# Layernorm statistics on ScalarE for most units, a reordered head, and other PSUM banks for the last unit's feed-forward

## The chip, the core and the metric

The kernel runs on one core of a Trainium2 chip. Its engines run side by side, each through its own instructions in the order of the program, and meet through semaphores: TensorE (PE in the profile; its weight loads are PEld), VectorE (DVE), ScalarE (ACT), GpSimd (POOL), and SyncE (SP), which issues the DMAs. The metric is the device time of one execution in microseconds; less is better.

## What is computed

A decoder layer on `x` of 4 x 256 x 256 in float32, in three parts with a residual each. First a state space model: layernorm, a projection to 2 x 512 channels, quantization, a causal convolution of 4 taps, silu, a projection to dt, B and C, softplus, a scan over time with 16 states for each of 512 channels, a gate, a Walsh-Hadamard transform and a projection. Then attention probabilities of a context, applied to a layernorm. Last a mixture of 8 experts (two per token) as LoRA around a shared feed-forward network.

```python
def _layernorm(x, axis=-1, eps=1e-05):
    m = jnp.mean(x, axis=axis, keepdims=True)
    v = jnp.var(x, axis=axis, keepdims=True)
    return (x - m) / jnp.sqrt(v + eps)
...
        dt = jax.nn.softplus(jnp.einsum('blr,dr->bld', dt_in, W_dt) + dt_bias)
...
        def step(h, inp):
            dt_t, u_t, B_t, C_t = inp
            dA = jnp.exp(dt_t[..., None] * A)
            h = dA * h + (dt_t * u_t)[..., None] * B_t[:, None, :]
            return (h, jnp.einsum('bdn,bn->bd', h, C_t))
...
        y = ys.transpose(1, 2, 0) + D[:, None] * u
        y = y * jax.nn.silu(z)
        y = fwht(y.transpose(0, 2, 1))
...
    x = x + _L0_attn_ref(_layernorm(x, axis=-1), ...)
    x = x + _L0_xattn_ref(ctx_512, ctx_512, mask_SxS2_bk1, mask_BxS2_bf0, _layernorm(x, axis=-1), ...)
    x = x + _L0_ffn_ref(_layernorm(x, axis=-1), ...)
```

## The kernel before

Channels lie on the 128 partitions in 4 tiles. A batch is a **front** (`f0` to `f3`: everything up to dt, B, C and the gate), a stretch of the **scan**, and a **rest** (the output projection `o_`, the attention `a_`, the third layernorm `n_`, the routing `g_`, the feed-forward `ffn_`, `p_` and `e_`). Batches 0 to 2 have one rest each (units 0 to 2); batch 3 is cut in two halves of time, units 3 and 4.

The scan has 128 steps, 32 a batch. For each step ScalarE makes the decays in one of two PSUM banks (`decays`, L1019), POOL the input (`scan_input`, L1212, ring of 3), VectorE scans (`scan`, L1461), TensorE turns the states (`turn_h`, L651), and VectorE adds them, weighed, to `acc` (`weigh`, L1472; the first state of each goes over ScalarE, L1029). `decays` of step k waits for the scan of step k-2.

The order of everything is written out by hand. Each engine runs over the same beats (8 a scan step; the loop begins at beat -288), and the tables `AT`, `AT_F0` to `AT_F3` and `AT_R0` to `AT_R4` say at which age each piece comes in that engine's program. The age of front b is beat - 256 b + 768, so the first beat is age 480 of front 0 and 224 of front 1; `AT` counts from the first beat. The ages of a unit count from its place in the scan. Within a beat the rests come before the fronts, and a front's pieces come in the order of its function `front`. A beat is no time: an engine takes its pieces in this order as soon as their semaphores allow, and whatever stands behind a waiting piece waits too.

Layernorm statistics are `norm_stats` (L1392 and L1395) on VectorE, called by `f_stats`, `a_stats` and `n_stats`; POOL makes the reciprocal root (`rstd`, `norm_scale`, L1179 to L1191) and ScalarE applies it (`norm`, L902).

In the head of front 0 eight PSUM banks serve for stages: `f_proj_z` 1 and `f_conv` 0 share `ffn_ps[1]`, the dt products use `r_ps` and `ffn_ps[0]`, `take` makes TensorE wait for a bank's readers. There also the Walsh-Hadamard transform is folded into the output weights: `hadamard4` on POOL (L1197 to L1201), `hadamard_out` on TensorE (L561) and ScalarE (L896). `rank_turn` (L734) needs the large load `ffn`. The feed-forward of every unit goes through two banks, `ffn_ps`: `ffn_base` (L765), `ffn_lora` (L779), activations on ScalarE (L1100, L1103), `ffn_gate` on VectorE (L1610), `ffn_pair` on POOL (L1246 to L1254), then `ffn_ranks` (L790), `ffn_down` (L803), `ffn_down_lora` (L811) and `e_out` (L1628).

## Time and profile before

| | us |
|---|---|
| median of 3 runs | 416.14 (415.66 to 417.71) |
| the profiled execution, whole | 416.82 |
| its span in the profile | 415.0 |
| busy: TensorE, VectorE, POOL, ScalarE | 344.2, 348.9, 281.9, 253.0 |
| first scan starts, last scan ends | 39.53, 350.20 |

The busy shares (83%, 84%, 68%, 61% of the span) are means over stages with different limits: VectorE is busy over 9 tenths of nearly every slice between a tenth and three quarters of the span, and 1 to 2 tenths of the last three, where TensorE is the full one. So the profile is best read stage by stage. A line such as L1392 stands for all calls of a helper. The duration of an instruction overlaps a little with its neighbour's, so the distance between starts says what an instruction takes of its engine. Matmul rows are merged: x8 is eight matmuls.

### The profile page before, as it was taken

Reading aid. Unit: us, or ns where it says so; the run is one execution under the profiler, and the core shown is the slowest. Engines: PE = TensorE matmul, PEld = TensorE weight load, DVE = VectorE, ACT = ScalarE, POOL = GpSimd, SP = SyncE. Lnnn points to the kernel's source line nnn. Section 1 sums busy time; section 2 is a strip of 40 time slices with the busy share of each in tenths; the row PEclk is TensorE's granted clock in tenths of the full one; section 3 lists DMA queues with packets and bytes.
Section 4 is the critical chain, followed back from the end, with each engine's and each line's share of the span. In section 5 each row is a group of like instructions: output and inputs, shape, how many; then the busy total and the mean of one; then the engine's idle time right before and its main releaser. Section 6 shows DMA issues by size and latency. Waiting matters only on the chain. (4 is left out here: it accounts for less than half of the span.)

```text
span 415.0 us, 6681 instructions
## 1 busy us (share of the span) xinstructions
PE 344.2 (83%) x1850; PEld 269.9 (65%) x1850; DVE 348.9 (84%) x584; ACT 253.0 (61%) x650; POOL 281.9 (68%) x360
## 2 busy tenths in 40 slices
PE   6886876386777788799979988788899999999986
PEld 3764644264455576488866766676658787688885
DVE  7944899999999999999999999899979989655221
ACT  3759878656654466788754695776664773205131
POOL 1703676476576475689997664799988899726564
PEclk9997988558689598989999997999989999999999
DMA  7921011111002111010102010110100000000000
GB/s 280 408 103 49 27 51 27 51 53 51 25 0 57 46 28 51 1 25 28 28 25 61 18 37 29 39 50 8 47 28 25 26 2 1 2 0 28 1 14 13
DMA packets 12500, 19.13 MB, mean 46 GB/s; under 512 B 1072, under 2 KB 8688, under 8 KB 12208
## 3 DMA queue, kind: packets, MB, share of 16 engines
q1 hardware_dynamic: 12464, 18.71, 13.8%
q8 instruction: 15, 0.25, 0.2%
q14 instruction: 21, 0.17, 0.1%
HBM read 17.59 MB, written 1.11 MB: 45 GB/s over the span
## 5 line engine op out<-in xcount | busy, mean ns | idle before, releaser
L1212 POOL TENSOR_TENSOR bu<-b_rep,dtu 128x512 f32<-128x512 f32 x128 | 162.7, 1277 | 82.6 <-DVE h L1461 63.5
L1019 ACT ACTIVATE decay<-dt,small 128x255 f32<-128x255 f32 (+1 forms) x320 | 122.6, 424 | 64.5 <-DVE h L1461 64.1
L1461 DVE TENSOR_TENSOR_SCAN h<-decay,bu 128x512 f32<-128x512 f32 x128 | 154.7, 1211 | 1.8 <-issue 0.9
L651 PE MATMUL h_t<-small,h 128*128 128x128 f32 x512 | 83.5, 297 | 36.8 <-DVE acc L1472 33.4
L651 PEld LDWEIGHTS h_t<-small,h 128*128 128x128 f32 x512 | 63.3, 152 | 56.8 <-DVE h L1461 31.5
L1472 DVE SCALAR_TENSOR_TENSOR acc<-h_t,c_t,acc 128x512 f32<-128x512 f32 x120 | 87.6, 730 | 4.6 <-PE h_t L651 4.3
L765 PE MATMUL work<-xf_t,ffn 128*128 128x256 f32 (+1 forms) x240 | 47.0, 340 | 1.2 <-ACT xf_t L1063 0.7
L1246 POOL TENSOR_TENSOR aw<-hg,h 128x256 f32<-128x256 f32 (+1 forms) x60 | 37.9, 637 | 9.8 <-DVE hg L1610 6.3
L765 PEld LDWEIGHTS work<-xf_t,ffn 128*128 128x128 f32 x240 | 37.9, 191 | 5.7 <-ACT xf_t L1063 1.3
L1610 DVE SCALAR_TENSOR_TENSOR hg<-ht,work 128x256 f32<-128x256 f32 (+1 forms) x60 | 21.4, 359 | 21.0 <-ACT h L1103 16.4
L582 PE MATMUL work<-xn_t,w_in 128*128 128x256 f32 x128 | 34.8, 425 | 4.6 <-DVE dt L1442 3.8
L1100 ACT ACTIVATE ht<-work 128x256 f32<-128x256 f32 (+1 forms) x60 | 20.1, 334 | 23.6 <-PE work L779 23.3
L582 PEld LDWEIGHTS work<-xn_t,w_in 128*128 128x128 f32 x128 | 26.6, 215 | 9.7 <-DVE dt L1442 4.3
L779 PE MATMUL work<-xad,ffn 128*128 128x256 f32 (+1 forms) x120 | 27.9, 358 | 4.7 <-DVE hg L1610 2.5
L779 PE MATMUL work<-xa,ffn 128*128 128x256 f32 (+1 forms) x120 | 25.5, 339 | 1.9 <-DVE xa L1593 1.9
L779 PEld LDWEIGHTS work<-xad,ffn 128*128 128x128 f32 x120 | 19.8, 199 | 8.1 <-issue 6.5
L790 PE MATMUL work<-aw,ffn 128*128 128x512 f32 (+1 forms) x60 | 23.6, 532 | 0.0
L803 PE MATMUL work<-ffn,aws 128*128 128x256 f32 x96 | 23.1, 380 | 0.0
L779 PEld LDWEIGHTS work<-xa,ffn 128*128 128x128 f32 x120 | 19.4, 191 | 4.0 <-DVE xa L1593 2.5
L1103 ACT ACTIVATE h<-work 128x256 f32<-128x256 f32 (+1 forms) x60 | 20.1, 335 | 0.9 <-POOL aw L1246 0.8
L601 PE MATMUL work<-q,conv_d 128*128 128x256 bf16 x126 | 18.3, 310 | 2.6 <-DVE dt_abs L1408 1.5
L1252 POOL TENSOR_TENSOR aws<-aw,e_rep 128x256 f32<-128x256 f32 (+1 forms) x30 | 18.6, 618 | 2.4
(161 smaller groups left out, 495.1 us busy)
## 6 DMA issues: line engine op xcount, KB each, us to landing
b_rep<-b_rows SPq DMA_DIRECT2D x32, 256.0 KB, 3.3
ffn<-in_ffn SPq DMA_DIRECT2D x1, 3912.0 KB, 14.0
x_t<-in_x SPq DMA_DIRECT2D x4, 256.0 KB, 3.4
w_in<-in_w_in SPq DMA_DIRECT2D x1, 1024.0 KB, 5.6
x_res<-in_x SPq DMA_DIRECT2D x4, 256.0 KB, 2.9
out<-x SPq DMA_DIRECT2D x3, 256.0 KB, 2.1
h<-in_w_x SPq DMA_DIRECT2D x1, 544.0 KB, 6.4
aw<-in_w_out SPq DMA_DIRECT2D x1, 512.0 KB, 7.5
```

Source lines behind the costliest of these rows:

```text
L582: last = mm(pair(bank, j), w_in[:, k, c * P:c * P + P], xn_t[:, k, :], start=(k == 0), stop=(k == DK - 1))
L651: last = turn(h_t[k % 2][:, c * P:c * P + P], h[:, (4 * g + c) % HRING, m * P:m * P + P], ident[:, :])
L765: mm(pair(bank, o)[:, cols], w[:, k, f * P:f * P + P], xf_t[:, k, cols], start=(k == 0 and o == 0), stop=False, skip_group_check=True)
L779: last = mm(pair(bank, o)[:, cols], lb[:, f * P:f * P + P], (xad if i else xa1)[:, o, cols], start=False, stop=True, skip_group_check=True)
L790: last = mm(pair(ffn_ps[0])[:, :, cols], la2[:, f, :], aw[:, f, :, cols], start=(f == 0), stop=(f == FT - 1))
L803: mm(pair(ffn_ps[1], a), aws[:, f, a * P:a * P + P], w2[:, f, :], start=(i == 0 and f == 0), stop=False, skip_group_check=True)
L1019: last = go(bank[:, j, 1:], dt[b % 2][:, c, cols][:, 1:], ACT.Exp, scale=a_log[:, c, n + j:n + j + 1])
L1212: made = tt(into, blocks_of(b_rep[:, g % BRING, :], blocks), dtu[b % 2][:, c:c + 1, cols].to_broadcast([P, blocks, cols.stop - cols.start] ...
L1246: tt(aw[:, f, i, cols], hg[:, j % 2, cols], h3[:, j % 2, cols], ALU.mult).then_inc(s["h_act"], 1)
L1461: ve.tensor_tensor_scan(h[:, k % HRING, :], decay[k % 2][:, :], bu[:, k % 3, :], 0.0, ALU.mult, ALU.add).then_inc(s["scanned"], 1)
L1472: stt(out=dst, in0=src, scalar=c, in1=dst, op0=ALU.mult, op1=ALU.add).then_inc(s["weighed"], 1)
L1610: stt(out=hg[:, j % 2, cols], in0=ht[:, j % 2, cols], scalar=1.0, in1=pair(ffn_ps[f % 2], 0)[:, cols], op0=ALU.add, op1=ALU.mult).then_inc ...
```

## The change

Statistics. For fronts 1 to 3 and units 0 to 2, `f_stats`, `a_stats` and `n_stats` leave VectorE and become `moments` on ScalarE: for each of the two tiles one pass that sums -x/256 into the place of the mean (so it is the mean negated), a wait for it, and one pass that sums the squares of x minus the mean. The passes' outputs go to scratch (`f_dev`, `a_dev`, `xf`). POOL then scales the sum of squares by 1/256 within the instruction that adds eps, and skips the negation. Front 0 and units 3 and 4 keep `norm_stats`.

Head. The pieces of front 0 and the set-up come in another order: `f_proj_z` 1 ahead of `f_conv`, both `f_xcopy` and `f_q` together behind front 1's statistics, `f_dtproj` straight behind `f_xproj`, `hadamard_out` on TensorE behind `f_proj_x` 0 and `f_proj_z` 0 of front 1 and on ScalarE at beat 280, `rank_turn` and `rank_copy` in the head, the masks before the convolution's sum. `hadamard4` waits for the split of `w_x` to be done. `f_split` copies dt before B and C. The Relu of front 0 becomes `f_pos` on VectorE.

Banks. The last unit's feed-forward uses the two decay banks and waits for all scans. Units 3 and 4 are interleaved on TensorE: unit 4's `ffn_base` begins when unit 3's last is issued, and unit 3's `ffn_down` and `ffn_ranks` come between unit 4's rounds.

Tables. All others are laid anew. Pieces of fronts 2 and 3 and of units 0 to 2 move mostly by a step or two; front 3's statistics move from age 476 to 200.

```diff
+FRONT_BY_ACT, REST_BY_ACT = range(1, BATCH), range(3)
...
-    "pe.rank_turn": (588,), "act.rank_copy": (584,), "act.split_wx": (0,), "act.split_wx_rest": (1,),
-    "dve.setup_wx_low": (2,), "dve.setup_weights": (0,), "dve.setup_masks": (5, 5, 5, 5), "pool.hadamard4": (0,),
-    "pe.hadamard_out": (2,), "act.hadamard_out": (8,), "dve.setup_conv": (0,), "dve.setup_wx": (1,),
+    "pe.rank_turn": (1,), "act.rank_copy": (6,), "act.split_wx": (0,), "act.split_wx_rest": (4,),
+    "dve.setup_wx_low": (3,), "dve.setup_weights": (0,), "dve.setup_masks": (2, 2, 2, 2), "pool.hadamard4": (0,),
+    "pe.hadamard_out": (3,), "act.hadamard_out": (568,), "dve.setup_conv": (0,), "dve.setup_wx": (1,),
...
-    "pe.f_proj_x": (480, 480), "pe.f_turn": (480,), "pe.f_conv": (481, 481), "pe.f_proj_z": (480, 481),
-    "pe.f_xproj": (482, 482), "pe.f_cturn": (484,), "pe.f_dtproj": (483, 484), "act.f_norm": (480,),
-    "act.f_xn_copy": (480,), "act.f_xcopy": (481, 483), "act.f_q": (481, 484), "act.f_tap": (482, 482, 485, 485),
-    "act.f_vtanh": (484, 487), "act.f_ztanh": (483, 487), "act.f_u": (486, 488), "act.f_split": (488,),
-    "act.f_ccopy": (491,), "act.f_abs": (489, 490), "act.f_exp": (489, 490), "act.f_softplus": (491,),
-    "dve.f_clip": (481, 482), "dve.f_conv": (483, 485), "dve.f_silu": (484, 485), "dve.f_uclip": (484, 485),
-    "dve.f_gate": (483, 485), "dve.f_dt": (486, 486), "dve.f_dtu": (486, 486), "pool.f_rstd": (480,),
-    "dve.f_stats": (480,), "sp.x_load": (580,), "sp.b_store": (692,),
+    "pe.f_proj_x": (480, 480), "pe.f_turn": (480,), "pe.f_conv": (481, 481), "pe.f_proj_z": (480, 480),
+    "pe.f_xproj": (482, 482), "pe.f_cturn": (483,), "pe.f_dtproj": (482, 482), "act.f_norm": (480,),
+    "act.f_xn_copy": (480,), "act.f_xcopy": (482, 482), "act.f_q": (482, 482), "act.f_tap": (483, 484, 484, 484),
+    "act.f_vtanh": (485, 486), "act.f_ztanh": (482, 482), "act.f_u": (486, 487), "act.f_split": (487,),
+    "act.f_ccopy": (488,), "act.f_abs": (487, 487), "act.f_exp": (487, 487), "act.f_softplus": (488,),
+    "dve.f_clip": (481, 481), "dve.f_conv": (483, 485), "dve.f_silu": (484, 486), "dve.f_uclip": (485, 486),
+    "dve.f_gate": (482, 482), "dve.f_pos": (486, 486), "dve.f_dt": (486, 486), "dve.f_dtu": (486, 486),
+    "pool.f_rstd": (480,), "dve.f_stats": (480,), "sp.x_load": (580,), "sp.b_store": (692,),
...
 AT_F1 = {
-    "sp.x_load": (684,), "sp.b_store": (672,), "pe.f_turn": (225,), "pe.f_proj_x": (228, 229),
-    "pe.f_conv": (229, 564), "pe.f_proj_z": (228, 229), "pe.f_xproj": (580, 580), "pe.f_cturn": (612,),
-    "pe.f_dtproj": (596, 620), "act.f_norm": (229,), "act.f_xn_copy": (231,), "act.f_xcopy": (512, 522),
+    "sp.x_load": (684,), "sp.b_store": (672,), "pe.f_turn": (225,), "pe.f_proj_x": (227, 228),
+    "pe.f_conv": (228, 564), "pe.f_proj_z": (227, 228), "pe.f_xproj": (580, 580), "pe.f_cturn": (612,),
+    "pe.f_dtproj": (596, 620), "act.f_norm": (227,), "act.f_xn_copy": (229,), "act.f_xcopy": (512, 528),
-    "act.f_exp": (600, 624), "act.f_softplus": (632,), "pool.f_rstd": (225,), "dve.f_stats": (226,),
+    "act.f_exp": (600, 624), "act.f_softplus": (632,), "pool.f_rstd": (224,), "act.f_stats": (225,),
...
 AT_R1 = {
...
+    "dve.o_skip": (328, 340), "dve.o_x1": (369,), "act.a_stats": (377,), "dve.a_gate": (377,), "dve.a_mask": (384,),
...
-        blank = sb("blank", [P, 512], BF16)
+        f_dev = sb("f_dev", [P, TT, D])
+        a_dev = sb("a_dev", [P, TT, D])
+        blank = f_dev[:, 0, :].bitcast(BF16)
...
+        def ffn_bank(u, i):
+
+            return decay[i] if u == UNITS - 1 else ffn_ps[i]
+
...
+                if u == UNITS - 1:
+                    pe.wait_ge(s["scanned"], STEP_ALL)
+                bank, n = ffn_bank(u, f % 2), 2 * FT * u + 4 * (f // 2) + f % 2 + 1
                 take(bank, ("h_copy", n), ("h_gate", n))
...
+            def moments(src, dev, mv, event, made, tiles):
+                for a in tiles:
+                    last = go(dev[:, a, :], src[:, a, :], ACT.Identity, scale=-1.0 / D, accum_out=mv[:, a, 0:1])
+                last.then_inc(event, 1)
+                act.wait_ge(event, made)
+                for a in tiles:
+                    last = go(dev[:, a, :], src[:, a, :], ACT.Square, bias=mv[:, a, 0:1], accum_out=mv[:, a, 1:2])
+                return last
+            def f_stats(b):
+                act.wait_ge(s["ld_xt"], 16 * (b + 1))
+                moments(x_t, f_dev, f_mv, s["f_mean"], b, range(TT)).then_inc(s["f_var"], 1)
+            def a_stats(u):
+                act.wait_ge(s["o_x1"], u + 1)
+                moments(x1, a_dev, a_mv, s["a_mean"], u + 1, unit(u)[1]).then_inc(s["a_var"], 1)
+            def n_stats(u):
+                b, tiles, cols, part = unit(u)
+                act.wait_ge(s["a_x2"], u + 1)
+                if u:
+                    act.wait_ge(s["n_turned"], before(u) + 1)
+                moments(x2[b % 2], xf, n_mv, s["n_mean"], u + 1, tiles).then_inc(s["n_var"], 1)
...
+                go(dt_in[:, :], pair(bank, 0), ACT.Copy, scale=QS).then_inc(s["f_dtin"], 1)
                 go(bc_t[:, :], pair(bank, 1)[0:2 * NS, :], ACT.Copy).then_inc(s["f_b"], 1)
-                go(dt_in[:, :], pair(bank, 0), ACT.Copy, scale=QS).then_inc(s["f_dtin"], 1)
...
-                for j in range(2):
+                for j in range(2) if b else ():
                     c = 2 * i + j
                     last = go(dt_pos[:, c, :], pair(front_bank(b, "dt", i), j), ACT.Relu, bias=dt_bias[:, c:c + 1])
-                last.then_inc(s["f_pos"], 1)
+                if b:
+                    last.then_inc(s["f_pos"], 1)
 
...
-            def rstd(rs, mv, scale, part):
+            def rstd(rs, mv, scale, part, summed):
+                n = D if summed else 1
                 count[0] += 1
-                ts(rs[:, part], mv[:, part, 1], EPS, scale, ALU.add, ALU.mult).then_inc(s["eps_added"], 1)
+                ts(rs[:, part], mv[:, part, 1], n * EPS, scale / n, ALU.add, ALU.mult).then_inc(s["eps_added"], 1)
                 pool.wait_ge(s["eps_added"], count[0])
                 return tt(rs[:, part], rs[:, part], minus_half[:, part], ALU.pow)
 
             made = [0]
 
-            def norm_scale(rs, nb, mv, part):
+            def norm_scale(rs, nb, mv, part, summed):
+                if summed:
+                    made[0] += 1
+                    rstd(rs, mv, 1.0, part, True).then_inc(s["rs_made"], 1)
+                    pool.wait_ge(s["rs_made"], made[0])
+                    return tt(nb[:, part], mv[:, part, 0], rs[:, part], ALU.mult)
                 made[0] += 2
                 ts(nb[:, part], mv[:, part, 0], -1.0, None, ALU.mult).then_inc(s["rs_made"], 1)
-                rstd(rs, mv, 1.0, part).then_inc(s["rs_made"], 1)
+                rstd(rs, mv, 1.0, part, False).then_inc(s["rs_made"], 1)
                 pool.wait_ge(s["rs_made"], made[0])
                 return tt(nb[:, part], nb[:, part], rs[:, part], ALU.mult)
 
             def hadamard4():
 
                 pool.wait_ge(s["ld_out"], 16)
...
+            def f_pos(b, i):
+                dve.wait_ge(s["f_abs"], 2 * b + i + 1)
+                dve.wait_ge(s["f_u"], 2 * b + 2)
+                for j in range(2):
+                    c = 2 * i + j
+                    last = ts(dt_pos[:, c, :], pair(front_bank(b, "dt", i), j), dt_bias[:, c:c + 1], 0.0, ALU.add,
+                              ALU.max)
+                last.then_inc(s["f_pos"], 1)
...
-                               op0=ALU.subtract, op1=ALU.mult)
+                               op0=ALU.add if u in REST_BY_ACT else ALU.subtract, op1=ALU.mult)
...
```

## Rows read from the trace of the kernel before

**Rows 1.** Busy time by stage: PE, PEld, DVE, ACT, POOL, clock, DMA share, GB/s.
```profile
11.98:23.87 11.89, 8.63 (x59) 7.10 (x58) 10.47 (x18) 10.46 (x19) 6.51 (x8) 1.00 0.93 371
39.53:304.30 264.77, 212.15 (x1107) 163.43 (x1107) 255.45 (x379) 181.68 (x444) 192.33 (x202) 0.87 0.12 35
304.30:350.20 45.90, 45.01 (x234) 36.16 (x233) 41.06 (x74) 28.86 (x94) 41.62 (x63) 0.99 0.04 13
350.20:412.90 62.70, 58.27 (x368) 49.20 (x366) 27.44 (x86) 16.57 (x67) 37.26 (x79) 1.00 0.02 7
180.00:220.00 40.00, 36.91 (x232) 32.21 (x230) 39.40 (x55) 29.97 (x71) 38.91 (x41) 1.00 0.07 21
36.50:43.20 6.70, 6.63 (x16) 4.99 (x16) 4.85 (x7) 6.46 (x12) 5.36 (x5) 0.55 0.01 2
```

**Rows 2.** Waits of DVE, 39.53 to 304.30: total us, times, longest.
```profile
DVE acc L1472 <- PE h_t L651: 1.8, 4, 1.0
...
DVE h L1461 <- ACT decay L1019: 0.3, 1, 0.3
```

**Rows 3.** Timeline of DVE, 132 to 134: start us, us, instruction.
```profile
132.75 0.72 DVE L1392 BATCH_NORM_STATS2 a_st<-x 128x6 f32<-128x256 f32 x2
133.50 0.25 DVE L1395 BATCH_NORM_AGGREGATE a_mv<-a_st 128x2 f32<-128x6 f32 x2
133.67 0.72 DVE L1472 SCALAR_TENSOR_TENSOR acc<-h_t,c_t,acc 128x512 f32<-128x512 f32 x1
```

**Rows 4.** Timeline of ACT, 140 to 142: an exponential with accumulated sum.
```profile
140.70 0.54 ACT L1045 ACTIVATE work<-work,a_nm,a_rs 128x256 f32<-128x256 f32 x1 [0.56 <-DVE a_nm L1519]
...
141.16 0.19 ACT L1045 ACTIVATION_READ_ACCUMULATOR work<-work,a_nm,a_rs 128x1 f32 x1
...
141.70 0.20 ACT L1045 ACTIVATION_READ_ACCUMULATOR work<-work,a_nm,a_rs 128x1 f32 x1
```

**Rows 5.** Timelines of ACT and DVE, 101 to 104.
```profile
101.28 0.87 ACT L1019 ACTIVATE decay<-dt,small 128x255 f32<-128x255 f32 x2 [0.90 <-DVE h L1461]
...
101.73 1.21 DVE L1461 TENSOR_TENSOR_SCAN h<-decay,bu 128x512 f32<-128x512 f32 x1
...
103.50 1.21 DVE L1461 TENSOR_TENSOR_SCAN h<-decay,bu 128x512 f32<-128x512 f32 x1
```

**Rows 6.** Loads of x_t and ffn: issues, and time to landing.
```profile
8.17 0.38 SPq L475 DMA_DIRECT2D x_t<-in_x  x1
...
10.32 0.43 SPq L470 DMA_DIRECT2D ffn<-in_ffn  x1
...
DMA to landing us min/median/max: 2.7/3.4/3.7
...
ffn<-in_ffn SPq DMA_DIRECT2D x1, 3912.0 KB, 14.0
```

**Rows 7.** Timeline of ACT in the head.
```profile
11.98 0.72 ACT L920 ACTIVATE dt_abs<-dt_abs,magic 128x512 f32<-128x512 f32 x1 [2.03 <-DVE dt_abs L1408]
...
23.15 0.72 ACT L952 ACTIVATE u<-v,magic 128x512 bf16<-128x512 f32 x1
...
32.39 0.87 ACT L981 ACTIVATE v<-work,small 128x256 f32<-128x256 f32 x2
...
33.89 1.28 ACT L994 ACT_TABLE_LOAD   x1
```

**Rows 8.** Timelines of PE and DVE, 14 to 44.
```profile
14.18 2.14 PE L601 MATMUL work<-q,conv_d 128*128 128x256 bf16 x18
...
18.05 2.13 PE L601 MATMUL h_t<-q,conv_d 128*128 128x256 bf16 x18 [1.74 <-ACT q L927]
...
26.83 1.99 PE L561 MATMUL work<-aw,had 128*128 128x256 f32 x8
...
43.22 0.69 DVE L1408 TENSOR_SCALAR dt_abs<-work 128x512 f32<-128x512 f32 x1 [0.83 <-PE work L582]
```

**Rows 9.** Timeline of PE in unit 4's FFN: one of four such waits.
```profile
397.31 0.68 PE L779 MATMUL work<-xad,ffn 128*128 128x128 f32 x4 [0.56 <-ACT h L1103]
```

More of the change, by code:

```diff
@@ L93 @@
-    "act.f_u": (584, 624), "dve.f_stats": (408,), "act.f_q": (464, 520), "sp.x_load": (480,),
-    "dve.f_silu": (548, 600), "sp.b_store": (696,), "pe.f_dtproj": (636, 724), "act.f_ztanh": (641, 680),
-    "dve.f_clip": (456, 512), "dve.f_dt": (736, 740), "pe.f_xproj": (628, 628), "act.f_norm": (416,),
-    "act.f_ccopy": (736,), "dve.f_conv": (528, 576), "dve.f_uclip": (577, 620),
+    "act.f_split": (624,), "act.f_softplus": (729,), "pe.f_proj_z": (636, 652), "act.f_xcopy": (472, 481),
+    "dve.f_dtu": (760, 760), "pe.f_turn": (436,), "act.f_exp": (680, 728), "act.f_vtanh": (488, 568),
@@ new lines @@
+    "act.f_abs": (664, 720), "pool.f_rstd": (428,), "act.f_tap": (480, 481, 488, 488), "pe.f_proj_x": (452, 468),
+    "act.f_xn_copy": (448,), "dve.f_gate": (644, 660), "pe.f_cturn": (668,), "pe.f_conv": (484, 548),
+    "act.f_u": (584, 584), "act.f_stats": (408,), "act.f_q": (472, 482), "sp.x_load": (480,),
+    "dve.f_silu": (496, 576), "sp.b_store": (696,), "pe.f_dtproj": (628, 716), "act.f_ztanh": (632, 656),
+    "dve.f_clip": (464, 476), "dve.f_dt": (740, 740), "pe.f_xproj": (612, 612), "act.f_norm": (432,),
@@ L97 @@
+    "act.f_ccopy": (672,), "dve.f_conv": (488, 568), "dve.f_uclip": (568, 580),
 }
 AT_F3 = {
[L100 to L103 removed]
@@ new lines @@
+    "pe.ffn_down_lora": (726,), "dve.a_x2": (372,), "pe.n_turn": (412,), "act.n_norm": (392,), "act.a_qk": (49,),
+    "pe.ffn_ranks": (588, 636, 636), "dve.g_hot": (436,), "sp.store": (784,), "dve.e_out": (728,), "pe.a_qk": (53,),
+    "sp.res_load": (296,), "dve.o_skip": (313, 320), "pe.g_logits": (421,), "act.n_copy": (409,),
+    "act.g_ecopy": (440,), "dve.g_select": (464,), "pe.g_turn_hot": (445,), "pe.g_turn_e": (436,),
+    "act.g_exp": (440,), "dve.o_x1": (344,), "act.a_stats": (352,), "dve.a_gate": (360,), "act.n_stats": (376,),
@@ L1105, in front @@
             def front(b, age):
+                for i in due("act.f_stats", age, f"f{b}"):
+                    f_stats(b)
                 for i in due("act.f_norm", age, f"f{b}"):
@@ L1135, in rest @@
                     a_qk(SEGMENTS[u][0])
+                for i in due("act.a_stats", age, f"r{u}"):
+                    a_stats(u)
                 for i in due("act.a_probs", age, f"r{u}"):
                     a_probs(u)
+                for i in due("act.n_stats", age, f"r{u}"):
+                    n_stats(u)
                 for i in due("act.n_norm", age, f"r{u}"):
@@ L1646, in front @@
                     f_gate(b, i)
+                for i in due("dve.f_pos", age, f"f{b}"):
+                    f_pos(b, i)
                 for i in due("dve.f_dt", age, f"f{b}"):
```

180 lines of the change are left out of this document (85 added, 95 removed).

## The prediction

> **What bounds the kernel now.** I read the busy time of each engine by stage first [rows 1], then what VectorE waits for in the middle stage [rows 2], then single instructions around the edits. Four stages show. In the head (to 39.53 us, the first scan) no engine is full: it is one dependent chain with ScalarE as its busiest part. From the first scan to 304.30 us VectorE is busy 255.45 of 264.77 us [rows 1]: it runs scan, weigh, scan, weigh and every other step waits its turn between them. Its longest wait there is 1.8 us in all, for a turn of `h` [rows 2], so it is the bound and each microsecond taken off it should shorten the stage. From 304.30 to 350.20 us TensorE is busy 45.01 of 45.90 us and VectorE 41.06 [rows 1]. From the last scan's end (350.20) to the end TensorE is busy 58.27 of 62.70 us [rows 1], the feed-forward (FFN) of units 2, 3 and 4 one after another. So from about 304 us on the end is set by when unit 2's FFN can start, plus TensorE's work from there; nothing of the change takes TensorE work away.
>
> **Statistics to ScalarE (fronts 1 to 3, `a_stats` and `n_stats` of units 0 to 2).** On VectorE one unit's statistics are two `bn_stats` (0.72 us for both) and two `bn_aggr` (0.25); from the start of the first to the start of the next instruction, 132.75 to 133.67 us, they take 0.92 us, 0.93 rounded with the other places [rows 3]. Nine sets leave VectorE. Front 1's runs in the head, where VectorE has room; it gives nothing. The other eight all lie in the full stage: 8 x 0.93 = **-7.4 us**. The later stages shift with them.
>
> What ScalarE gets instead: two passes over two tiles each. The nearest row is the exponential with an accumulated sum: 0.54 us and 0.19 us for reading the accumulator, and a pair of tiles runs from 140.70 to 141.90, 1.20 us [rows 4]. Two such pairs with a wait between them are 2.4 us a set, less perhaps 0.2 because the first pass has no column operand. ScalarE is busy 181.68 of 264.77 us in the middle stage [rows 1], so 8 x 2.4 = 19 us fit. The question is the burst. Decay banks are a ring of two. In the barest stretch the decay of step k+2 starts at 101.28, ScalarE having been idle 0.90 us, and is ready at 102.15 for a scan at 103.50 [rows 5]: slack 0.90 + 1.35 = 2.25 us for a burst of 2.4, so 0.1 to 0.2 us of stall a set where nothing else lies between two scans, and none elsewhere. One place waits directly: for unit 1 `a_stats` and `a_gate` have nearly the same age (377), with one scan and weigh (1.77 us, the distance of the scans in [rows 5]) after `o_x1`; the gate waits some 0.6 us. Bounds of the whole: 0 (all hidden) and 8 x 2.4 less 8 x 0.1 = 18 us (none hidden). I take **+1.0 us**, near the lower end, because the softplus, a burst with two table loads, passes between scans and VectorE still waits only 0.3 us for a decay in the whole stage [rows 2]. POOL loses one small instruction a set and has 72 us of idle time in the stage: nothing.
>
> The Trainium skill, "ScalarE: Activation LUTs", section "Rules for kernel authors", says against this edit that adding and multiplying belong on VectorE, which is faster per element. The trace agrees on the price (0.93 against 2.4 us); priced by engine time alone the edit would lose 8 x 1.5 = 12 us. The rows say that VectorE is the full engine, so I go by them.
>
> **The head.** Four edits act on the path to the first scan.
> Front 1's statistics now stand on ScalarE ahead of `f_xcopy` of front 0. They wait for the second load of `x_t`, issued at 8.17 us; such loads land 2.7 to 3.7 us after issue [rows 6], so at about 11.6, and end at 14.0. The first quantizing copy ran at 11.98 [rows 7]. From there to the end of `f_u` at 23.87 ScalarE was busy 10.46 of 11.89 us [rows 1], and the new order does the same pieces: 14.0 + 10.5 + a few waits. Followed piece by piece: both copies and both quantizations end at 16.9, both gate tanhs at 18.0. `f_proj_z` 1 now stands before `f_conv` 0 and uses its bank, so the convolution waits for the gate on VectorE, 18.9 us, instead of starting at 14.18; at 2.13 us each the two convolutions end at 23.2 instead of 20.2 [rows 8]. Then come sum, tanh, silu, clip and `f_u` as before, with `rank_turn` between, which waits for the large `ffn` load (landed by 24.3 us [rows 6]) and is covered. `f_u` ends at 27.0: 3.1 us later.
> From there to the scan took 15.66 us. TensorE's Hadamard products (26.83, 1.99 us) no longer stand ahead of `f_dtproj` [rows 8] and their copies are off ScalarE: 0.9 us, as they overlap the copies of the split by half. The dt columns are copied first: 0.3. The Relu of front 0 goes to VectorE, idle here: of its two pairs (0.87 us each, 0.7 from start to next start) 1.2 us leave the chain, since the second Abs then waits 0.2 for its product [rows 7]. Together 2.4 us. The head changes by 3.1 - 2.4 = 0.7, and with 0.2 for `f_pos` between Abs and dt I take **+0.9 us**. Bounds: -2.4 (if the statistics are hidden) and +4.
>
> **The Hadamard products go behind.** They stand now between `f_proj_z` 0 and `f_proj_x` 1 of front 1. These products waited in the kernel before for dt and ran 36.56 to 43.2 us at half clock (granted 0.55 [rows 1]), and VectorE, in program order, waited 0.83 us for them ahead of the clip at 43.22 with the scan of step 2 behind it [rows 8]. Eight matmuls more ahead of that clip cost 2.0 us at full clock, 3.3 at half. The head's 0.9 shifts both sides. TensorE waits less before (it gets `f_proj_x` 0 later), so I take **+2.1 us**, bounds 0 and 3.3. Behind the clip: scan 2, the gate, scan 3, all of VectorE.
>
> **The decay banks for the last unit.** Unit 4 no longer takes turns with unit 3 in two PSUM banks, and its wait for the last scan costs nothing, as that has ended 25 us earlier. It doesn't shorten TensorE's work; it fills holes. In unit 4's FFN TensorE waits 0.56 us for an activation copy in each of four rounds [rows 9], 2.2 us, and unit 3's ranks now lie there. In the whole tail TensorE is idle 4.4 us, 0.5 of it behind its last instruction [rows 1]. I take **-2.5 us**, bounds 0 and -3.9. The closing chain (last ranks, mask, sum, LoRA product, `e_out`) stays.
>
> **New tables elsewhere.** Most pieces move by one or two steps inside the full stage; VectorE's own idle time there is 9.3 us [rows 1], so a better order could give some back and a worse one take some: 0, within 2 either way.
>
> **The sum.** -7.4 + 1.0 + 0.9 + 2.1 - 2.5 = -5.9 us. The profiled execution took 416.8 us, 1.8 of it outside its span of 415.0; that gives 410.9, and as it lay 0.7 above the median, **410.2 us** on the median's scale.
>
> **Rivals.**
> A, the head wins what its edits remove. If the second `x_t` lands early or the waits behind the convolution shrink, `f_u` is not late: -2.4 instead of +0.9 in the head, and the Hadamard products run at full clock in the time won, 0 instead of +2.1. That gives 410.2 - 5.4 = 404.8. For it: ScalarE has 2 us idle ahead of 11.98. Against: it is the busiest engine of that stretch. 0.22.
> B, POOL takes over as the bound. From 180 to 220 us POOL is busy 38.91 of 40 us [rows 1], so VectorE's relief may count only before 180 us (front 2 and 3, unit 0: four sets), and half is lost: 410.2 + 3.7 = 413.9. Against: none of the sets lies in this window, and what is relieved before it lets POOL begin earlier. 0.15.
> C, slower: ScalarE's bursts meet its own. The mechanism is the decay ring of [rows 5]: where a set meets a quantization and the taps (some 2.5 us in a row), the decay comes late and VectorE stands. Place: between each set and the next scan. At 1.6 us of stall for each of eight, 12.8 instead of 1.0, the kernel takes 422; from 1.1 us a set it is slower than now by more than the bound. Against: slack of 2.25 us and 0.3 us of such waits now. 0.07.
> D, `Square` is not in the active table set. Then each set adds two loads of 1.28 us [rows 7], the burst is 5.0 us against 2.25 of slack, 2.7 us each: 410.2 - 1.0 + 22 = 431. The Trainium skill, same page, section "Table sets: the hidden batching unit", names relu, copy, identity and abs as being in every set and does not name square there; no row shows a square. 0.03.
> E, the change in banks does nothing, because unit 3's ranks wait for POOL: 412.7. 0.06.
> My forecast, 406.5 to 413, has 0.47.
>
> **How the numbers follow.** About 0.5%, 2.1 us, is what a measurement of this kernel can tell from no change: faster means under 414.1, slower over 418.2. Forecast, A, E and half of B lie below 414.1: 0.47 + 0.22 + 0.06 + 0.07 = 0.82. The other half of B gives 0.08 of same, with 0.01 of C. Slower: 0.06 of C and 0.03 of D, 0.09. The range takes in A with its spread (2 below it) and B with its own (2 above): 403.0 to 415.5 us.
>
> **What would show it.** The groups by line: no `bn_stats` for fronts 1 to 3 and units 0 to 2, and Identity and Square passes of 0.4 to 0.5 us with reads of 0.19. VectorE's waits for a decay under 1.5 us. First scan at 40.4 us, `f_clip` 1 of front 1 near 46 us after a wait of about 3 us for TensorE. Last scan's end at about 350.2 - 7.4 + 1.0 + 3.0 = 346.8. TensorE idle in the tail near 2 us. The prediction is wrong if the first scan is before 39.5, if the last scan ends after 349, or if ScalarE shows new table loads.

## The result, and the profile after

The changed kernel takes **402.21 us** (median of 4 runs, 400.26 to 403.51) against 415.9 us (415.04 to 417.71), a ratio of 0.966 with a 95% interval of 0.961 to 0.971. I had said 410.2 us, 403.0 to 415.5: the direction holds, the time lies 8 us below the forecast and 0.8 us below the range.

The profiled execution has a span of 398.5 us and is the fastest of its four (400.26 us). A second profile of the same kernel, from the experiments below, has 401.2 us and is the slowest of its six (403.04 us), so the two stand on either side of the median. By stages, in us, the idle time being a window's length less VectorE's busy time in it:

| | before | after | after, second profile |
|---|---|---|---|
| first scan starts | 39.53 | 42.04 | 43.08 |
| first scan to end of last scan | 310.67 | 294.84 | 296.58 |
| of this, VectorE busy | 296.51 | 289.25 | 289.42 |
| of this, VectorE idle | 14.16 | 5.59 | 7.16 |
| last scan to end | 64.8 | 61.6 | 61.6 |

So 2.5 to 3.5 us are lost in the head, some 7 us of VectorE's work are gone, some 7 to 8.6 us of its idle time too, and the tail is 3.2 us shorter. The idle time is what I hadn't put in the sum. It differs between executions of one kernel by some 2 us (5.59 and 7.16 here; the kernel before has 14.16, and the same orders with the banks alone changed, which take the same time, 11.99), so a difference of two single profiles is no better than that.

The busy time by stage of the changed kernel (length, then PE, PEld, DVE, ACT, POOL, granted clock, DMA share, GB/s), the answer to [rows 1]; the second line is the u projection's place:

```profile
12.00:27.11 15.11, 10.84 (x66) 8.81 (x65) 10.24 (x18) 12.29 (x28) 5.39 (x6) 0.95 0.77 296
27.11:32.00 4.89, 4.22 (x25) 2.81 (x25) 0.00 (x0) 0.50 (x3) 1.59 (x2) 0.69 0.01 3
42.04:336.88 294.84, 242.84 (x1330) 190.95 (x1329) 289.25 (x416) 224.22 (x596) 228.76 (x256) 0.93 0.11 33
336.88:398.50 61.62, 58.34 (x376) 50.38 (x374) 28.09 (x88) 17.65 (x70) 39.12 (x82) 1.00 0.03 10
```

What VectorE waits for from the first scan to the last, answering [rows 2]. Of the kernel before the same view has 4.1 us for a turn of `h` and 2.8 for `ht`:

```profile
DVE acc L1534 <- PE h_t L660: 2.2, 2, 1.3
DVE h L1523 <- POOL bu L1264: 1.1, 1, 1.1
DVE h L1523 <- ACT decay L1058: 0.7, 3, 0.3
DVE hg L1672 <- ACT ht L1139: 0.5, 1, 0.5
```

One set of statistics on ScalarE, answering [rows 3] and [rows 4]. From 132.10 to the next instruction at 134.05 it takes 1.95 us, and a decay stands on either side:

```profile
131.57 0.46 ACT L1058 ACTIVATE decay<-dt,small 128x255 f32<-128x255 f32 x1
132.10 0.42 ACT L919 ACTIVATE a_dev<-x 128x256 f32<-128x256 f32 x1
132.42 0.19 ACT L919 ACTIVATION_READ_ACCUMULATOR a_dev<-x 128x1 f32 x1
...
133.04 0.51 ACT L923 ACTIVATE a_dev<-x,a_mv 128x256 f32<-128x256 f32 x1
...
134.05 0.46 ACT L1058 ACTIVATE decay<-dt,small 128x255 f32<-128x255 f32 x1
```

The head, answering [rows 7] and [rows 8]. Front 1's first pass waits for its load and `f_u` ends at 27.11; then the projection of `u` and the first scan; at the end the clip I had expected near 46 us after a wait of 3. It comes at 44.30 with no wait in this profile; in the second one, further below, it waits 1.4 us:

```profile
13.03 0.42 ACT L919 ACTIVATE f_dev<-x_t 128x256 f32<-128x256 f32 x1 [2.38 <-DMA x_t<-in_x]
...
26.39 0.72 ACT L989 ACTIVATE u<-v,magic 128x512 bf16<-128x512 f32 x1 [0.56 <-DVE v L1488]
```
```profile
27.26 4.21 PE L629 MATMUL h_t<-u,w_x 128*128 128x256 bf16 x24 [1.71 <-ACT u L989]
...
40.48 1.89 PE L570 MATMUL work<-aw,had 128*128 128x256 f32 x8
42.20 1.89 PE L591 MATMUL work<-xn_t,w_in 128*128 128x256 f32 x8
```
```profile
42.04 2.34 DVE L1523 TENSOR_TENSOR_SCAN h<-decay,bu 128x512 f32<-128x512 f32 x2 [1.05 <-POOL bu L1264]
44.30 0.67 DVE L1460 TENSOR_SCALAR dt_abs<-work 128x512 f32<-128x512 f32 x1
```

The tail: all waits of TensorE that the view lists from the last scan to the end. The first fence is the kernel after, the second the kernel before. The four waits of [rows 9] are gone:

```profile
PE h_t L660 <- DVE acc L1534: 0.4, 2, 0.2
PE work L725 <- ACT xf_t L1102: 0.2, 1, 0.2
```
```profile
PE work L779 <- ACT h L1103: 2.2, 4, 0.6
PE work L779 <- DVE hg L1610: 0.8, 2, 0.6
```

### The profile page after: what moved, and what is told of

Same layout as the page of the kernel before. It is cut to its first block and busy times, and to the rows that moved or that the text cites. A ratio compares the mean times of both kernels' runs of the same rounds, so it can differ in the third digit from the quotient of the medians.

```text
span 398.5 us, 6717 instructions
## 1 busy us (share of the span) xinstructions
PE 332.7 (83%) x1850; PEld 263.6 (66%) x1850; DVE 340.9 (86%) x552; ACT 267.4 (67%) x718; POOL 278.6 (70%) x354
## 5 line engine op out<-in xcount | busy, mean ns | idle before, releaser
L776 PE MATMUL work<-xf_t,ffn 128*128 128x256 f32 (+1 forms) x192 | 40.1, 355 | 2.0 <-DVE hg L1672 1.8
L776 PEld LDWEIGHTS work<-xf_t,ffn 128*128 128x128 f32 x192 | 32.2, 190 | 6.0 <-issue 3.0
L1139 ACT ACTIVATE ht<-work 128x256 f32<-128x256 f32 (+1 forms) x48 | 16.9, 351 | 12.2 <-PE work L790 11.7
L1672 DVE SCALAR_TENSOR_TENSOR hg<-ht,work 128x256 f32<-128x256 f32 (+1 forms) x48 | 17.9, 377 | 7.8 <-ACT h L1142 5.0
L790 PE MATMUL work<-xad,ffn 128*128 128x256 f32 (+1 forms) x96 | 22.6, 359 | 2.4 <-DVE hg L1672 1.7
L790 PE MATMUL work<-xa,ffn 128*128 128x256 f32 (+1 forms) x96 | 21.9, 356 | 0.8 <-DVE xa L1655 0.8
L801 PE MATMUL work<-aw,ffn 128*128 128x512 f32 (+1 forms) x48 | 20.0, 546 | 1.1 <-issue 1.1
L1306 POOL TENSOR_TENSOR aws<-aws,aw 128x256 f32<-128x256 f32 (+1 forms) x30 | 18.5, 617 | 2.4
L790 PEld LDWEIGHTS work<-xad,ffn 128*128 128x128 f32 x96 | 15.9, 190 | 5.1 <-issue 3.9
L790 PEld LDWEIGHTS work<-xa,ffn 128*128 128x128 f32 x96 | 16.2, 190 | 2.7 <-DVE xa L1655 1.3
```

The lines of the kernel that those rows point to most:

```text
L776: mm(pair(bank, o)[:, cols], w[:, k, f * P:f * P + P], xf_t[:, k, cols], start=(k == 0 and o == 0), stop=False, skip_group_check=True)
L790: last = mm(pair(bank, o)[:, cols], lb[:, f * P:f * P + P], (xad if i else xa1)[:, o, cols], start=False, stop=True, skip_group_check=True)
L801: last = mm(pair(ffn_bank(u, 0))[:, :, cols], la2[:, f, :], aw[:, f, :, cols], start=(f == 0), stop=(f == FT - 1))
```

## The experiments

Two kinds of theory stood after the result. **The sum**: the change's parts add up, the statistics give what I said and something else gives 8 us. **The order**: the ages in the tables decide what a part costs, so that its price can't be told without them. All ratios are to the kernel before, with 95% intervals; the profiles' windows run from the first scan to the last.

### Which part carries the gain

The statistics alone, all tables, head and banks as before (the cut shows three of the nine sets; the others move in the same way):

```diff
+FRONT_BY_ACT, REST_BY_ACT = range(1, BATCH), range(3)
-    "dve.f_stats": (408,), "dve.a_stats": (340,), "dve.n_stats": (361,),
+    "act.f_stats": (408,), "act.a_stats": (340,), "act.n_stats": (361,),
```

> The kernel before with one part of the change: the statistics of fronts 1 to 3 and units 0 to 2 on ScalarE, at the ages that they had on VectorE. Old tables, old head, old banks. Theory R (relief of VectorE's instructions, as predicted): 415.9 - 7.4 + 1.0 = 409.5 us, VectorE idle between first and last scan still about 14 us. Theory I (the sets take idle time with them, because a freer VectorE lets the others run ahead): 402 to 405 us with that idle time at 6 to 8 us. Theory S (ScalarE's bursts stall the scans without new tables): 414 us or more, with waits for decays of several us.

427.42 us, 1.029 (1.022 to 1.035): 11.5 us slower. The scans' stage grew from 310.67 to 317.44 us, though VectorE's busy time fell from 296.5 to 291.4. Another 2.4 us of this profile lie in the head: with front 1's set on ScalarE the first scan starts at 41.88 us instead of 39.53 in the old order too.

The reverse, the whole change with every set of statistics back on VectorE at the new ages:

```diff
-FRONT_BY_ACT, REST_BY_ACT = range(1, BATCH), range(3)
+FRONT_BY_ACT, REST_BY_ACT = (), ()
```

> The changed kernel with one part undone: all statistics back on VectorE, at the ages that the new tables give them. Theory R: 402.2 + 7.4 - 1.0 = 408.6 us, VectorE idle in the scan stage as in the changed kernel (some 6 us). Theory I: 413 us or more, idle time back at 10 to 14 us. Theory T (the tables alone closed the idle time): 408.6 us as R, and stats_alone keeps its 14 us of idle time.

409.37 us, 0.986 (0.979 to 0.992). The statistics are worth 409.4 - 402.2 = **7.2 us** in the new order, and what else the change does is worth 6.5 us. In this profile VectorE idles 6.65 us between the scans against 14.16 before: with the new tables and without the moved statistics some half of it is gone. (The profile is of the fastest of four executions, 406.63 us, so this is the favourable end.)

The tables of fronts 2 and 3 and units 0 and 1 as before, all else new, with the statistics on ScalarE:

```diff
-AT_F2, AT_F3, AT_R0, AT_R1 of the change
+AT_F2, AT_F3, AT_R0, AT_R1 of the kernel before
```

> The changed kernel with the old tables for fronts 2 and 3 and units 0 and 1 (the statistics stay on ScalarE, at the old ages). Theory T (the new middle tables closed VectorE's idle time): 406 to 410 us, VectorE idle in the scan stage 10 us or more. Theory R or I (the tables carry nothing): 402 to 403 us.

420.55 us, 1.013 (1.005 to 1.020). And the same with the statistics on VectorE, the fourth corner of the square:

> The changed kernel with the old tables of fronts 2 and 3 and units 0 and 1 and all statistics back on VectorE. It closes a square: old or new middle tables, statistics on VectorE or ScalarE; the three others took 420.6 (old, ScalarE), 402.2 (new, ScalarE) and 409.4 us (new, VectorE). If tables and statistics only add up: 420.6 + 7.2 = 427.8 us. If the new tables are what lets ScalarE take the sets, and carry little by themselves: 410 to 413 us, VectorE idle 8 to 12 us in the scan stage.

418.47 us, 1.002 (0.997 to 1.006); its ten executions spread from 414.0 to 422.1 us, so this corner is known to some 3 us only. Medians in us:

| middle tables | statistics on VectorE | on ScalarE | moving them gives |
|---|---|---|---|
| of before | 418.5 | 420.6 | +2.1 |
| new | 409.4 | 402.2 | -7.2 |
| new tables give | -9.1 | -18.3 | |

The parts don't add up: the same nine sets give 7 us in the new order and nothing, or a loss, in the other. The +2.1 itself isn't shown, as the intervals of the two corners overlap; that it isn't -7.2 is. The order theory holds.

The banks alone, with the old tables, and the banks with the new tables of units 2 to 4:

```diff
+            return decay[i] if u == UNITS - 1 else ffn_ps[i]
```

> The kernel before with the decay banks for unit 4's FFN and its wait for the scans, no table changed. If the banks by themselves fill holes: 415.9 - 2.5 = 413.4 us. If the holes close only through the interleaved order of units 3 and 4: 415.9 us, and the four waits of 0.56 us in unit 4's FFN are still there.

415.92 us, 1.000 (0.996 to 1.004); the tail keeps its 64.8 us. A second pair of banks gives nothing while TensorE's order doesn't interleave the two units. The interleaved order with the old banks wasn't run, so that it needs the banks isn't shown.

```diff
-AT_R2, AT_R3, AT_R4 of the kernel before
+AT_R2, AT_R3, AT_R4 of the change, their statistics on VectorE
```

> The kernel before with the decay banks and the new tables of units 2, 3 and 4, statistics on VectorE, the rest old. Interleaved units and banks give the tail's 3.2 us and what the new order of unit 2 gives: 412 to 413 us. If the tail needs nothing of the rest and unit 2's order carries part of the idle time: 408 to 411 us.

416.68 us, 1.000 (0.996 to 1.003), but the tail fell to 61.9 us. Those 3 us came back in the scans' stage, which takes 311.1 us here and 308.0 in the profile of the banks alone; 2.7 of them are idle time of VectorE in the scans 80 to 95 (3.39 against 0.68). I take it that unit 2's new ages don't fit its old neighbours.

The change with the old tables of units 2 to 4 and the old banks:

```diff
-AT_R2, AT_R3, AT_R4 of the change
+AT_R2, AT_R3, AT_R4 of the kernel before, unit 2's statistics still on ScalarE
-            return decay[i] if u == UNITS - 1 else ffn_ps[i]
+            return ffn_ps[i]
```

> The changed kernel with the old tables of units 2, 3 and 4 and the old banks (statistics on ScalarE as changed). If the tail is worth what was measured from the last scan to the end: 402.2 + 3.2 = 405.4 us. If unit 2's order carries much of VectorE's closed idle time too: 408 us or more.

428.35 us, 1.024 (1.017 to 1.031), 26 us above the changed kernel, of which the tail's 64.8 us are only 3. VectorE's idle time in the last 48 scans is 26.8 us there, against 3.2 in the changed kernel. Two of its longest stops, and what TensorE runs ahead of the first:

```profile
305.36 6.14 PE L1061 MATMUL work<-aw,ffn 128*128 128x512 f32 x8
```
```profile
313.71 0.75 DVE L1794 SCALAR_TENSOR_TENSOR acc<-h_t,c_t,acc 128x512 f32<-128x512 f32 x1 [5.37 <-PE h_t L922]
321.46 0.69 DVE L1940 SCALAR_TENSOR_TENSOR xa<-work,hot_t 128x512 f32<-128x512 f32 x1 [3.74 <-PE work L1061]
```

Unit 2 comes into TensorE's queue at ages made for another unit 1, and the turn of `h` that VectorE awaits at 313.71 stands behind 6.1 us of rank products (L1061) and the down products behind them. Tables of neighbouring units are one piece of work. No run exchanges a single one of the four middle tables.

### Where a set of statistics stands on ScalarE

In the profile of the statistics alone, VectorE's idle time by sixteen scans shows two places (windows between scan starts, length less busy time, us):

| scans | before | statistics alone | one age moved | two ages moved | after | after, front 3 back |
|---|---|---|---|---|---|---|
| 48 to 63 | 1.71 | 6.88 | 6.88 | 3.59 | 0.47 | 3.65 |
| 96 to 111 | 3.55 | 9.94 | 4.94 | 4.91 | 1.87 | 1.87 |
| other six | 8.89 | 9.23 | 8.28 | 9.52 | 3.25 | 4.56 |

The second place, ScalarE and then VectorE. `a_stats` of unit 2 stands ahead of the tanh of unit 1's FFN, starts only when `x` is there, and the gate `hg` waits for both:

```profile
293.14 0.42 ACT L1178 ACTIVATE a_dev<-x 128x256 f32<-128x256 f32 x1 [1.03 <-DVE x L1813]
...
295.08 1.22 ACT L1316 ACTIVATE decay<-dt,small 128x127 f32<-128x127 f32 x4
296.25 0.36 ACT L1397 ACTIVATE ht<-work 128x256 f32<-128x256 f32 x1
```
```profile
296.97 0.42 DVE L1929 SCALAR_TENSOR_TENSOR hg<-ht,work 128x256 f32<-128x256 f32 x1 [3.20 <-ACT ht L1397]
...
305.49 0.42 DVE L1929 SCALAR_TENSOR_TENSOR hg<-ht,work 128x256 f32<-128x256 f32 x1 [3.43 <-ACT ht L1397]
```

Its age moved behind that tanh, nothing else:

```diff
-    "act.a_stats": (340,),
+    "act.a_stats": (345,),
```

> stats_alone with one age changed: unit 2's attention statistics at 345 instead of 340 on ScalarE, that is behind the two FFN activations of unit 1 that stand at beat 856. In stats_alone the set ran 293.1 to 295.1 us ahead of them and VectorE, whose gate stands ahead of its next scan, waited 3.2 us. If order in ScalarE's queue is the mechanism: this wait goes and the kernel is 2 to 3.5 us faster, 424 to 425.5 us. If ScalarE's load is the mechanism: the wait turns up elsewhere and the time stays at 427.4 us.

422.80 us, 1.017 (1.012 to 1.021): 4.6 us from one age. The two waits of 3.20 and 3.43 us became 0.78 and 0.83.

The first place is front 3's set at age 476, behind a softplus with two table loads and ahead of a decay. With its age as in the change too:

```diff
-    "pool.f_rstd": (484,), "act.f_stats": (476,),
+    "pool.f_rstd": (220,), "act.f_stats": (200,),
```

> The old order of instructions, statistics on ScalarE, with the ages of two sets changed: a_stats of unit 2 from 340 to 345 (as in shifted_set) and now also f_stats of front 3 from 476 to 200, with its rstd on POOL from 484 to 220. In stats_alone front 3's set stood at 176.47 to 178.43 us on ScalarE, right behind a burst with two table loads and ahead of the decay of the next scan, which VectorE then awaited for 1.57 us at 179.32, and 1.71 us more for a copy at 182.25; the sixteen steps 48 to 63 had 6.88 us of idle VectorE against 1.71 in the kernel before. Theory that the cost of a set is its place in ScalarE's queue: these sixteen steps lose about 3 to 4 us of idle time, the kernel takes 422.8 - 3.5 = 419 us. Rival, that ScalarE's added load as such (15 us) is what the old order can't carry: no change outside what was won by the first age, 422 to 423 us.

417.46 us, 1.004 (1.001 to 1.007): 5.3 us more. Two sets put at other ages took back 10 of the 11.5 us. ScalarE is busy 224.77, 224.67 and 224.71 us between the scans in the three kernels: its load is the same.

The mirror image, this one age undone in the changed kernel:

```diff
-    "pool.f_rstd": (220,), "act.f_stats": (200,),
+    "pool.f_rstd": (484,), "act.f_stats": (476,),
```

> The changed kernel with one age undone: f_stats of front 3 back from 200 to 476 (its rstd from 220 to 484). Theory of the place in the queue: the set stands again ahead of unit 0's activations and a decay, steps 48 to 63 get 1 to 4 us of idle VectorE (0.47 in the changed kernel), the kernel takes 403 to 406 us. Rival, that only the amount counts: 402 us, the same as the changed kernel.

406.28 us, 0.974 (0.968 to 0.979), against 401.56 for the changed kernel on the same chip: **+4.7 us**; the two profiles differ by 3.6 us, 3.2 of it as idle time in the scans 48 to 63 (3.65 against 0.48). ScalarE and VectorE there:

```profile
173.70 1.28 ACT L1401 ACT_TABLE_LOAD   x1
...
176.06 0.44 ACT L1181 ACTIVATE f_dev<-x_t 128x256 f32<-128x256 f32 x1
...
178.02 1.65 ACT L1320 ACTIVATE decay<-dt,small 128x255 f32<-128x255 f32 x4
```
```profile
178.90 1.23 DVE L1785 TENSOR_TENSOR_SCAN h<-decay,bu 128x512 f32<-128x512 f32 x1 [2.19 <-ACT decay L1320]
```

In the changed kernel the same set runs alone between two decays at 92.24 us. How long a burst the ring of decays bears shows when each of the eight sets in the stage is made twice, the second time into scratch:

```diff
+                for i in range(0 if dev is f_dev and made == 1 else 2 * TT):
+                    if i < TT:
+                        go(more[:, i, :], src[:, i, :], ACT.Identity, scale=-1.0 / D, accum_out=more_mv[:, i:i + 1])
+                    else:
+                        go(more[:, i, :], src[:, i - TT, :], ACT.Square, bias=mv[:, i - TT, 0:1], accum_out=more_mv[:, i:i + 1])
```

> The changed kernel with each of the eight statistics sets of the scan stage made twice as long on ScalarE: its four passes are issued once more into a scratch that nobody reads (front 1's is left as it is). A set is 1.95 us, so eight bursts become 3.9 us. If the new tables leave ScalarE room and 2.25 us of slack at the decay ring is what counts (rival C's mechanism), each doubled set stalls VectorE by about 1.7 us: 402.2 + 13 = 415 us with waits for decays above 5 us. If ScalarE's queue is as loose as its share of busy time says (224 of 295 us): 402 to 404 us.

410.25 us, 0.987 (0.982 to 0.992): 8 us more, between the two theories. A doubled set runs 3.71 us (81.32 to 85.03 us for front 2's), so it adds 1.76 us, 14 us for the eight. VectorE's idle time between the scans rises to 13.34 us, and its waits for decays from 0.7 to 4.6 us in all, in seven places. The three longest, the first two right behind the doubled sets of fronts 2 and 3:

```profile
85.91 1.22 DVE L1792 TENSOR_TENSOR_SCAN h<-decay,bu 128x512 f32<-128x512 f32 x1 [1.33 <-ACT decay L1327]
97.97 1.22 DVE L1792 TENSOR_TENSOR_SCAN h<-decay,bu 128x512 f32<-128x512 f32 x1 [0.74 <-ACT decay L1327]
305.10 1.22 DVE L1792 TENSOR_TENSOR_SCAN h<-decay,bu 128x512 f32<-128x512 f32 x1 [1.29 <-ACT decay L1327]
```

A burst of 3.71 us less the slack of 2.25 that I read from [rows 5] is 1.46; the rows show 1.33 and 0.74. At the third place, behind unit 2's set, other pieces stand between the set and the decay.

### The head

The changed kernel with the order of the head before, front 1's statistics on VectorE, the Relu of front 0 on ScalarE (and the old order of the two copies in `f_split`; the turn of the rank column stays in the head):

```diff
-FRONT_BY_ACT, REST_BY_ACT = range(1, BATCH), range(3)
+FRONT_BY_ACT, REST_BY_ACT = (2, 3), range(3)
-AT, AT_F0 and the early ages of AT_F1 of the change
+AT, AT_F0 and the early ages of AT_F1 of the kernel before, with "pe.rank_turn": (2,), "act.rank_copy": (8,)
```

> The changed kernel with the old head: old order of front 0 and the set-up, Hadamard products ahead of the dt products, Relu on ScalarE, front 1's statistics on VectorE; the turn of the rank column stays in the head, behind the products of u. The rest is the changed kernel. If the new head costs what its first scan shows (42.04 against 39.53 us): 402.2 - 2.5 = 399.7 us, first scan at 39.5 to 40. If what is lost at the first scan is won back by the Hadamard products behind (the fourth scan is only 0.2 us late in the changed kernel): 402 us.

400.06 us, 0.961 (0.956 to 0.965). Only front 1's statistics back on VectorE, the rest of the new head kept:

```diff
-FRONT_BY_ACT, REST_BY_ACT = range(1, BATCH), range(3)
+FRONT_BY_ACT, REST_BY_ACT = (2, 3), range(3)
```

> The changed kernel with one set taken back: front 1's statistics on VectorE at the same age, everything else as changed. no_stats had its first scan at 39.05 us against 42.04 in the changed kernel, and both have the new head; if front 1's set on ScalarE is the whole difference, the first scan comes at 39 to 39.5 us, the scan stage stays at 295 us, and the kernel takes 402.2 - 2.7 = 399.5 us or less. If the head's loss lies in the reordering (as the prediction had it), the first scan stays at 41.5 us or more and the time at 402 us.

400.97 us, 0.964 (0.959 to 0.969); first scan at 39.98. The first scan comes 2.1 us earlier than in the changed kernel's first profile, the time is 1.2 us less, with overlapping intervals. The new head with sixteen idle products on TensorE around the turn of the rank column, behind the convolution, to hold its clock up:

```diff
+                warm(7)
...
+                warm(9)
```

> The changed kernel with 16 idle matmuls of 384 columns in bfloat16, 7 ahead of the turn of the rank column and 9 behind it, on TensorE, where it waits for u before the x projection; their result is not used. If the projection took 4.21 instead of 2.88 us because the granted clock fell while TensorE stood: the clock stays at 1.00, the projection takes 2.9 us, the first scan comes at 40.8 instead of 42.0 us and the kernel takes 401.0 us. If the clock fell for another cause: 4.2 us and no gain, 402.2 us or slightly more.

402.19 us, 0.963 (0.959 to 0.968): no gain. The clock stayed at 1.00 and the projection of `u` did take 2.88 us, but the first scan came at 42.63. The head was late before the added products: the convolution began at 21.36 us instead of 19.46, after products at a granted clock of 0.68 (9 to 18 us) instead of 0.81. From the start of the convolution to the first scan this profile needs 21.3 us, the two of the changed kernel 22.6 and 23.7. So the test is spoiled by another stretch at a lower clock; what holding the clock up is worth stays open.

Both heads once more, on one chip:

> The changed kernel once more, on the chip of the two above and of the next: 402.2 us, 399 to 404. It is the yardstick for them.

> The changed kernel with the order of the head before (front 1's statistics on VectorE, the Relu of front 0 on ScalarE), which took 400.06 against 402.21 us on another chip. If the new head costs what the first scans say (42.04 against 41.17 us in one execution each), this is 0.9 us below the changed kernel on the same chip; if it costs nothing, both are within 0.5 us.

401.56 us, 0.964 (0.960 to 0.968), against **399.96 us**, 0.961 (0.956 to 0.965). The old head was the faster one both times, by 2.1 and 1.6 us; each pair of intervals overlaps, so I call it likely and not shown. It has the lowest median of all kernels here, below both kernels of the case. In the second profile of the changed kernel a stretch at a lower clock comes back: from 40 to 44 us the granted clock is 0.59, and VectorE waits 1.4 us for a product ahead of the clip of front 1. The projection of `u` in the profiles of these two runs, new head and old head:

```profile
27.12 5.39 PE L629 MATMUL h_t<-u,w_x 128*128 128x256 bf16 x24 [2.14 <-ACT u L989]
```
```profile
26.01 2.88 PE L890 MATMUL h_t<-u,w_x 128*128 128x256 bf16 x24 [1.48 <-ACT u L1250]
```

## Why the prediction was wrong

**Statistics to ScalarE: right, with a condition I didn't see.** I had -7.4 for VectorE and +1.0 for the bursts of eight sets; all nine moved against none gives -7.2. That holds front 1's set, which I had priced in the head and which costs about 1.2 us (402.2 against 401.0), so the eight give some -8.4, and VectorE's busy time between the scans is 8.3 us less (297.56 against 289.25). A set takes 1.95 us of ScalarE, not 2.4, so it fits the slack of 2.25, and VectorE waits 0.7 us for decays in all, where I allowed under 1.5. The rule I weighed, in the Trainium skill's "ScalarE: Activation LUTs", section "Rules for kernel authors", would have had VectorE keep the work. The rows agree on the price, 0.92 us there against 1.95; they decided rightly that the full engine's time is what counts. But I priced the bursts from the barest stretch only. The price is that of the place: two of nine sets, left at their old ages, cost 4.6 and 5.3 us.

**The new tables: the step that failed.** I put them at "0, within 2 either way". What the runs leave for all tables is about -4 us (the sum below), over half of what I missed by. The square gives -9.1 us for the middle tables with the statistics on VectorE and -18.3 with them on ScalarE, where old tables stand beside new ones, and the change with its statistics on VectorE has some 5 to 7.5 us less idle time between the scans than the orders of before (6.65 against 11.99 and 14.16). I had put the term at 0 without a reason: the bound of -2 was no bound but a guess, with 9.3 us of idle time in the window that I had read. That window also ended early, at 304.30 us, as I took the stage behind it as bound by TensorE; the last 16 scans idled 2.57 us before and 1.07 after, the 16 ahead of them 3.55 and 1.87. The lower end for better tables was the whole idle time of VectorE between the scans, -14. "Most pieces move by one or two steps" was read too lightly as well: in the tables of fronts 2 and 3 and units 0 and 1, 64 of the 127 moved groups of pieces move by more than two steps (16 beats). The longest way of any is that of front 3's statistics, from age 476 to 200, and that one matters: it alone is 4.7 us in the changed kernel. I listed it and didn't ask what stood at 476.

**TensorE as the bound from 304 us on: too strict.** I let VectorE's gain pass through because the stage would shift as a whole; that it also shrank, I excluded. The last scan ended at 336.88 us and not at 346.8.

**The head: near in its sum by luck, wrong in its parts.** `f_u` ended at 27.11 us; I had 27.0. But front 1's passes began at 13.03 us and not at 11.6, since the load of `x_t` let them go 4.7 us after its issue at 8.38; they ended at 14.97 and not at 14.0, and the way from there to `f_u` took 0.9 us less than I had. From there I expected the first scan at 40.4 and it came at 42.04 (43.08 in the second profile). 1.3 us of this are the projection of `u`, 4.21 us instead of the 2.88 of the kernel before. Against that, the Hadamard products behind it cost nothing in the first profile instead of +2.1: TensorE ran them in 1.89 us at full clock, not at the 0.55 of [rows 1], and the clip had no wait. There the fourth scan started 0.3 us earlier than before (46.61 against 46.91) and the fifth 0.3 us later (48.30 against 48.04). In the second profile the clip waited 1.4 us, and the two scans came 2.3 and 2.9 us late (49.19 and 50.89). So what the Hadamard products cost seems to go with the clock of the execution. I had +3.0 for both together; the first scan says +2.5 to +3.5, and the comparison with the old head some 2 us.

**The tail: right.** -3.2 us against -2.5, from the four waits of [rows 9] that the other unit's work now fills. I had said that the banks don't shorten TensorE's work but let it fill holes; now it is shown that the banks alone give nothing and that with the interleaved order they do.

**The rivals.** A (the head wins) is out: the first scan came later. B (POOL takes over) is out: in the scans 64 to 79, where POOL is busy 36.25 of 38.24 us, VectorE idles 0.09. D is out: the pass with `Square` brings no table load (nine loads in both kernels); the Trainium skill, "ScalarE: Activation LUTs", section "Table sets: the hidden batching unit", left that open. E is out with the tail. C (ScalarE's bursts meet its own) is not what happened, but it was the best-founded rival: its mechanism, a late decay, appears with 2.19 us as soon as one age is undone, and with the statistics moved in the old order the kernel takes 427.4 us, more than the 422 I gave it. I had the place wrong: not a quantization, but the softplus's table loads and the FFN's tanh.

The sum with what the runs show, in medians: the eight sets some -8.4, the head about +2.2 (front 1's set 1.2, its new order 1.0: 401.0 against 400.0 for the old head), the tail -3.2. To the -13.7 us measured that leaves -4.3 for the tables. It is a remainder, and the two terms of the head lie within their intervals, so it stands for some -3 to -5. I had -6.4, +3.0, -2.5 and 0. The range, by its own rule of 2 us beyond A and B, would have been 402.8 to 415.9 and not 403.0 to 415.5; the measured time lies below that too.

**What stays open.** Which pieces of the middle tables take away the idle time when the statistics stay on VectorE (-9.1 us in the square) isn't settled piece by piece. The granted clock between the scans is 0.93 in the changed kernel, 0.92 without the moved statistics and 0.89 before and in the statistics alone. Executions of the same mean clock tell how much can hang on it. At 0.930 to 0.936 over the whole span the kernel before took 413.6 to 415.2 us (ten executions) and the changed kernel 401.3 to 403.5 (six): some 11.5 of the 13.7 us are there at the same clock. For the tables without the moved statistics it is otherwise. At 0.921 to 0.926 the corner with the old middle tables took 414.0 to 414.5 us (three executions), and at 0.925 the one with the new tables took 412.0 (one), so most of that -9.1 us seems to go with a higher clock. Whether a steadier TensorE is a cause or a result of fewer stops no run separates.

## What to carry to other kernels

When work moves from a full engine to one with room, price the place in the receiving queue and not only the load: ask at each new place what stands behind it and who waits for that. In a program with hand-written or searched orders, a new table is a part of the change with its own bound, which for VectorE here was its whole idle time in the stages touched. An order is tuned as a whole: a moved piece in the old order, or one unit's new order among old neighbours, says little about the change.

## What the runs showed of the hardware

The projection of `u` (24 products) took 2.88 us in all eight profiles with the old order of the head, and 4.17 to 5.39 us in seven of ten with the new one (2.88 in the three others, one of them with the sixteen idle products), at a granted clock of 0.69 (27.11 to 32.00 us) and 0.50 (27 to 32 in the second profile), where the kernel before had 1.00. TensorE was busy 2.34 of the 5.20 us before it in the new head and 2.53 of the 4.00 us in the old. That alone doesn't settle it: two kernels with the same new head and all statistics on VectorE had 2.88 us after 1.01 busy of 4.52 us, and 5.30 us after 1.12 of 5.28. The kernel before has a stretch at a lower clock too, 0.55 at 36.50 to 43.20 us. A clock of 1.00 is the level of 2.4 GHz and 0.50 that of 1.2; 0.69 and 0.55 are stretches with both.

An accumulated sum on ScalarE costs an instruction of 0.19 us per tile for its reading. The passes themselves, 128x256, take 0.40 us for Identity and 0.49 for `Square` with a column as bias. Four passes with reads take 1.95 us, twice VectorE's 0.92.
